# Four of 48 batches of slot products move from GpSimd to VectorE

## The edit

VectorE makes the products of batches 9, 21, 33 and 45; GpSimd makes those of the other 44. The instruction is the same, 1280 elements in each partition. VectorE issues it one batch ahead of its use, before its first addition of batch 8, 20, 32 or 44. Each maker counts on a semaphore of its own, and TensorE waits on the one that belongs to the batch.

```diff
+OWN_BATCHES = range(9, BATCHES, 12)
...
         def slot_rhs(eng, b):
             own = slice(b * BATCH, (b + 1) * BATCH)
             eng.tensor_tensor(
                 batch_of(rhs, b).rearrange("p s (a r) -> p s a r", r=BIN),
                 edges[:, own, 1:1 + NM].unsqueeze(3).to_broadcast([P, BATCH, NM, BIN]),
-                in_bin[:, own, :].unsqueeze(2).to_broadcast([P, BATCH, NM, BIN]), ALU.mult).then_inc(rhs_ready, 1)
+                in_bin[:, own, :].unsqueeze(2).to_broadcast([P, BATCH, NM, BIN]), ALU.mult).then_inc(own_rhs if b in OWN_BATCHES else rhs_ready, 1)
...
                     pool.wait_ge(slot_mm, BATCH * (b - TURNS + 1))
-                slot_rhs(pool, b)
+                if b not in OWN_BATCHES:
+                    slot_rhs(pool, b)
...
                 for k in range(BATCH):
                     s = b * BATCH + k
+                    if k == 0 and b + 1 in OWN_BATCHES:
+                        dve.wait_ge(slot_mm, BATCH * (b + 2 - TURNS))
+                        slot_rhs(dve, b + 1)
                     dve.wait_ge(slot_mm, s + 1)
...
                     pe.wait_ge(target_ready, s // BATCH + 1)
-                    pe.wait_ge(rhs_ready, s // BATCH + 1)
+                    b = s // BATCH
+                    own_before = sum(o <= b for o in OWN_BATCHES)
+                    if b in OWN_BATCHES:
+                        pe.wait_ge(own_rhs, own_before)
+                    else:
+                        pe.wait_ge(rhs_ready, b + 1 - own_before)
```

More of the change, by code:

```diff
@@ L249, in build @@
         qk_mm, qk_ev, v_mm, v_ev = sem("qk_mm"), sem("qk_ev"), sem("v_mm"), sem("v_ev")
-        apart_ready, target_ready, rhs_ready = sem("apart_ready"), sem("target_ready"), sem("rhs_ready")
+        apart_ready, target_ready = sem("apart_ready"), sem("target_ready")
+        rhs_ready, own_rhs = sem("rhs_ready"), sem("own_rhs")
         slot_mm, low_added, slot_added = sem("slot_mm"), sem("low_added"), sem("slot_added")
```

## The computation

```python
def _sparse_attention(z, row, col, bias, Wq, bq, Wk, bk, Wv, bv, Wo, bo):
    q = (z @ Wq + bq).reshape(L, H, D)
    k = (z @ Wk + bk).reshape(L, H, D)
    v = (z @ Wv + bv).reshape(L, H, D)
    scale = 1.0 / jnp.sqrt(jnp.asarray(D, z.dtype))
    scores = jnp.einsum('ehd,ehd->eh', q[row], k[col]) * scale + bias
    m = jax.ops.segment_max(scores, row, num_segments=L)
    p = jnp.exp(scores - m[row])
    ssum = jax.ops.segment_sum(p, row, num_segments=L)
    alpha = p / ssum[row]
    out = jax.ops.segment_sum(alpha[:, :, None] * v[col], row, num_segments=L)
    return out.reshape(L, C) @ Wo + bo
...
# twice: the relational layer
w = jnp.einsum('rb,bio->rio', att, basis)
x_j = x[col]
for r in range(NUM_RELATIONS):
    gate = jax.nn.sigmoid(x_j @ gate_w[r, :, 0])
    msgs.append(gate[:, None] * x_j @ w[r])
msg = jnp.where((edge_type == 0)[:, None], msgs[0], msgs[1])
agg = jax.ops.segment_sum(msg, row, num_segments=x.shape[0])
return agg + x @ root + bias
```

## The kernel as it stood

| | before |
|---|---|
| median of 3 runs | 643.53 us (642.14 to 644.43) |
| the profiled execution | 641.44 us, span 639.7 us |
| busy in the span | PE 554.8, DVE 318.5, POOL 266.6, ACT 193.3 us |
| chain that ended last | PE 70%, DMA 15%, DVE 9%, issue 3%, ACT 2% |
| L1006, the slot product, on that chain | 16% |
| L781, the addition of a slot, on that chain | 2% |

### Its profile

How to read it: one execution, slowest core, us unless ns; L and a number is a source line. 1 busy time by engine, 2 the same in 40 slices (tenths; PEclk the granted TensorE clock), 3 DMA queues, 4 the chain that set the end, 5 groups by cost and what they waited for, 6 DMA issues and landing times.

```text
span 639.7 us, 6601 instructions
## 1 busy us (share of the span) xinstructions
PE 554.8 (87%) x1975; PEld 259.7 (41%) x1975; DVE 318.5 (50%) x763; ACT 193.3 (30%) x427; POOL 266.6 (42%) x221
## 2 busy tenths in 40 slices
PE   4677888895566799999979999879999999999996
PEld 1112222221110465555545555338844444444442
DVE  7992853005600399899896688765023300330033
ACT  0214211000000897877705444315211111001200
POOL 9577777777562899999910011200000000000000
PEclk9997999999787799999988999997999999999999
DMA  8994999999799700000020305270000000000001
GB/s 311 406 416 180 389 408 376 412 398 404 256 422 421 305 2 1 2 1 2 1 99 34 132 1 176 76 208 1 1 1 0 1 0 0 0 1 0 0 17 49
DMA packets 25586, 94.50 MB, mean 148 GB/s; under 512 B 4176, under 2 KB 6608, under 8 KB 18768
## 3 DMA queue, kind: packets, MB, share of 16 engines
q1 hardware_dynamic: 20880, 89.63, 36.4%
q0 software_dynamic: 4384, 4.43, 2.0%
q10 hardware_dynamic: 288, 0.03, 0.0%
HBM read 84.41 MB, written 9.67 MB: 147 GB/s over the span
## 4 chain that ended last, share of the span: by engine, by line
PE 70%; DMA 15%; DVE 9%; issue 3%; ACT 2%; another core or an unknown queue 0%; SPq 0%; DVEq 0%; POOL 0%; ACTq 0%
PE ps L895 32%; PE ps L1006 16%; DMA ring<-whole 13%; PE ps L917 6%; PE ps L1072 5%; PE ps L1019 4%; PE ps L1040 3%; PE ps L1028 2%; DVE dense L781 2%; PE ps L890 2%; DVE dense L750 1%; DVE dense L633 1%; DMA ring<-left 1%; ACT dense L481 1%; DVE pool_mem L810 1%
## 5 line engine op out<-in xcount | busy, mean ns | idle before, releaser
L436 POOL DMA_INDIRECT edge_rows<-pool_mem x128 | 124.0, 969 | 50.2 <-issue 44.4
L781 DVE TENSOR_TENSOR dense<-ps,dense 128x160 f32 x384 | 103.0, 319 | 56.6 <-PE ps L1006 55.4
L917 PE MATMUL ps<-ring,wrows 128*32 128x512 f32 x576 | 93.7, 708 | 30.6 <-DMA ring<-whole 26.4
L1006 PE MATMUL ps<-ring,pool_mem 128*128 128x320 f32 x384 | 113.6, 450 | 6.3 <-ACT pool_mem L546 3.8
L280 POOL TENSOR_TENSOR ring<-pool_mem 128x1280 f32<-128x1280 f32 x48 | 110.8, 2338 | 15.7 <-PE ps L917 14.1
L1006 PEld LDWEIGHTS ps<-ring,pool_mem 128*128 128x128 f32 x384 | 67.4, 192 | 52.9 <-DVE dense L781 28.8
L895 PE MATMUL ps<-dense,qk 128*128 128x512 f32 x192 | 83.1, 592 | 0.0
L537 ACT ACTIVATE ring<-iota_f,pool_mem 128x128 f32<-128x128 f32 x192 | 61.2, 390 | 1.6
L917 PEld LDWEIGHTS ps<-ring,wrows 128*32 128x32 f32 x576 | 18.7, 119 | 95.2 <-issue 36.3
L895 PE MATMUL ps<-pool_mem,dense 128*128 128x512 f32 x128 | 55.8, 594 | 1.6 <-ACT pool_mem L607 1.6
L895 PEld LDWEIGHTS ps<-dense,qk 128*128 128x128 f32 x192 | 36.2, 190 | 44.0 <-issue 44.0
(11 more groups left out here) (138 smaller groups left out, 536.6 us busy)
## 6 DMA issues: line engine op xcount, KB each, us to landing
ring<-whole SPq DMA_DIRECT2D x48, 1024.0 KB
ring<-left SPq DMA_DIRECT2D x16, 768.0 KB
w_rows<-wrows SPq DMA_DIRECT2D x16, 256.0 KB
dense<-w_rows SPq DMA_DIRECT2D x16, 256.0 KB
edge_rows<-dense POOLq DMA_DIRECT2D x2, 1296.0 KB, 10.5
pool_mem<-edge_rows SPq DMA_DIRECT2D x1, 2160.0 KB, 11.7
edge_rows<-pool_mem POOLq DMA_INDIRECT x128
ring<-w SPq DMA_DIRECT2D x1, 2048.0 KB, 7.5
```

What stands on the lines that cost most here:

```text
L436: pool.indirect_dma_start(out=edge_rows, out_offset=bass.IndirectOffsetOnAxis(ap=edge_idx[:, j:j + 1], axis=0), in_=fields[:, j, :], in_of ...
L781: dve.tensor_tensor(to, got[:, own], to, ALU.add).then_inc(added, 1)
L917: last = mm(ps[32 * q:32 * q + 32, 4 + bank, :], att_blk[:, layer, v].rearrange("p t i -> p (t i)"), ring[:, k, block * C:(block + 1) * C] ...
L1006: mm(ps[:, s % SLOT_BANKS, 0:SLOT_W], targets[:, turn, :], rhs[:, turn, :], start=True, stop=True).then_inc(slot_mm, 1)
```

## A guess before measuring

The prediction took VectorE to set the pace of the slot stage: four products at 5.8 us, less 0.4 us of hidden gap, gave 643.5 + 5.4 = 648.9 us, between 646.2 and 651.0, with a chance of 0.88 for slower.

## Timing with the edit

Change in run time: +1.6%.

The changed kernel takes 653.15 us (median of 4 runs, 650.15 to 655.79) against 642.9 us before: ratio 1.0159, 95% interval 1.0123 to 1.0195. It is 10.2 us slower; 5.4 us were forecast, with an upper bound of 651.0 us.

The account below looks back on a forecast made before the run.

Parts of the forecast that it names:

- VectorE sets the pace, GpSimd doesn't: Slot stage: TensorE's weight loads wait 101 times for VectorE's additions, 27.6 us in all, and no wait for GpSimd appears.
- The gap of 0.45 us in two batches is the loading of the offsets: VectorE, slot stage: the 0.45 us gap comes once in two batches, as the loading does; true waits for GpSimd would give 638.5 us.
- An undisturbed product on VectorE takes 1.45 to 1.5 us: VectorE, slot stage: 1280 elements at about 1.06 ns each over a fixed 150 ns; 1.45 us where neighbours overlap.
- Four of them cost 5.8 us: VectorE, slot stage: the four products moved from GpSimd add 5.8 us to the engine that sets the pace.
- TensorE catches up while VectorE adds the four slots it has, so no second gap arises: Slot stage: TensorE stands until VectorE's product is made, then catches up during four slots of additions, about 2.1 us.
- A part of the gap hides behind the product, 0.4 us in all: VectorE, slot stage: part of the 0.45 us gap may hide behind each long instruction, at most 1.8 us; 0.4 us taken off.
- The delay reaches the end: After the slot stage: the attention waits for the last addition, so all of the delay reaches the kernel's end.

## Review

### Why the prediction was right on the direction and wrong on the size

The main cause of the slowdown: the change puts four long instructions on VectorE, the engine that sets the pace of the slot stage, and each of them that begins while GpSimd makes a product (weights times sources, for a batch of four slots) stands still until GpSimd is done. Four products of 1.49 us are 6.0 us, and in the profiled execution two of them took 3.46 us, 2 x 1.97 = 3.9 us more. With the two engines kept apart all four took 1.49 us, and the kernel was 5.1 us slower than before (648.17 against 643.11 us) in place of 10.2 us.

- **VectorE sets the pace, GpSimd doesn't: right.** With GpSimd's four products left out and nothing put in their place the kernel took 642.61 us, ratio 0.9996 (0.9966 to 1.0026); VectorE still took 4.73 us for the 16 additions of two batches and the gap behind them. The prediction read this from the waits: TensorE waited for VectorE and never for GpSimd, though GpSimd was the busier of the two.
- **The gap of 0.45 us in two batches is the loading of the offsets (the places at which VectorE adds), not want of work: right.** It stayed with less work on GpSimd. In the trace of the kernel before, a load of 0.60 us ends 0.22 us before the first addition of each pair of batches but the first.
- **An undisturbed product on VectorE takes 1.45 to 1.5 us: right.** It was worked out from two shorter instructions of the profile and measured 1.49 us, and 1.41 us from its start to the next addition.
- **Four of them cost 5.8 us: this step failed.** It added durations as if the two engines didn't touch each other, so it put the overlap at nothing. In the profiled execution the four took 9.9 us. The two instructions from which the estimate came read one input from PSUM; the product reads both from SBUF, as does GpSimd's. With VectorE's weights read from PSUM (other numbers, the same count) all four took 1.49 us, one of them begun 0.23 us into a product of GpSimd that lasted its usual 2.34 us, and the kernel took 646.91 us, 3.8 us more than before. Without the collision the two kernels were thus 5.1 and 3.8 us slower, near the forecast of 5.4 us, and with it 10.2 us. The Trainium skill, "SBUF — State Buffer", sections "Who interferes with whom" and "Summary: rules for kernel authors", says that a VectorE instruction with two SBUF inputs contends with a GpSimd instruction that reads SBUF, and that whichever comes second blocks until the first is done. This trace agrees in both directions: VectorE 3.46 us in place of 1.49 us, and GpSimd 3.59 us in place of 2.34 us where VectorE went first. By that rule, as an estimate from these durations, one product would cost VectorE between 1.5 and 1.5 + 2.34 = 3.8 us here, four of them 6 to 15 us.
- **TensorE catches up while VectorE adds the four slots it has, so no second gap arises: failed behind the long products.** TensorE stood for 3.96 us twice, and the granted clock was at 0.50 (the 1.2 GHz level) for some 3 and 7 us, in which a slot took TensorE 2 x 0.51 us and VectorE 2 x 0.27 us. From the first addition behind a product to the first addition of the next pair of batches VectorE took 4.94 and 5.06 us at the two products of 1.5 us, and 5.38 and 5.97 us at the two of 3.46 us: against the mean of the former, 0.4 and 1.0 us were lost. This is read from the trace of the changed kernel; no run held the clock up by itself.
- **A part of the gap hides behind the product, 0.4 us in all: right, and a little more.** The gap ahead of all four products is 0.28 us in place of 0.45 us, 0.7 us in all.
- **The delay reaches the end: right.** What follows the stage took 306.85 us before and 306.54 us after.

Together: from their starts to the next addition the four products took 1.46 + 3.39 + 3.38 + 1.41 = 9.6 us, 0.7 us of gap were hidden, and 1.4 us were lost behind the lower clock. That is 10.3 us; the stage grew by 10.63 us, the rest being small gaps that lie elsewhere in either trace. How often the products collided in the executions without a trace isn't known; the times of the changed kernel spread over 650.15 to 655.79 us, and the trace is of the fastest.

### What to carry to other kernels

Before work is moved from a busy engine to a less busy one, ask which of them the waits name: GpSimd's products filled nearly all of its time here and the relief of 9.4 us was worth nothing, while 6.0 us of undisturbed products on VectorE cost 3.8 and 5.1 us. And an instruction is priced together with what the other engine does at that moment: on VectorE beside GpSimd, count how many inputs come from SBUF, and don't carry over how freely an instruction ran from one whose operands lie elsewhere. Two ways out of the collision were measured here: letting the two engines wait for each other, and reading one of VectorE's inputs from PSUM. Neither made the move pay, and what it costs to put the right weights into PSUM wasn't measured.

### What the runs showed of the hardware

- Two instructions with two SBUF inputs, one on VectorE and one on GpSimd, didn't share but followed one another: 1.49 us became 3.46 us, or 2.34 us became 3.59 us, by who was first. With one input of VectorE's in PSUM both kept their 1.49 and 2.34 us.
- All seven products of VectorE that began inside one of GpSimd, in two traces, ended 1.35 us after it, wherever in it they began: they took 1.52 to 3.46 us.
- For the same 1280 elements VectorE needs 1.49 us and GpSimd 2.34 us.
- The two standstills of TensorE of 3.96 us brought the granted clock to 0.50, half of what it was before. In the slot stages of the changed kernel and of the three others that make products on VectorE, all three standstills of 3.3 to 4.0 us did so, and four of the twelve of 1.9 to 2.3 us.
